# Signs kept on chip as two-channel 16-bit words, with the convolution's planes formed from them twice

## What was changed

Channel c and channel c + 128 of a pixel lie side by side as two bytes of a 16-bit word. ScalarE writes the signs as bytes, VectorE turns them into words (one bitwise pass) that stay on chip for all images, and VectorE makes the four planes from words with three 16-bit passes, in the first stretch and again in the second. Two planes come from one pass over 1024 elements. GpSimd makes no planes. Each plane byte carries an offset (8), whose share of the convolution is measured once by 48 matmuls with one column and put into the bias of ScalarE's copies. The plane scratch in HBM goes; z is stored in full. The result is one VectorE pass that leaves its sum, for both output halves; the squares are ScalarE's for both halves. In the tail 20 images' z is resident by then and 12 come through a ring (before: 16 kept, 5 loaded late, 11 through the ring).

```diff
@@ the planes before
-        def transform(eng, plane, par):
-            d = [img[:, par, :, 1:1 + H, k:k + W - 1:2] for k in range(4)]
-            left, right, op = ((d[0], d[2], ALU.subtract), (d[1], d[2], ALU.add),
-                               (d[2], d[1], ALU.subtract), (d[1], d[3], ALU.subtract))[plane]
-            return eng.tensor_tensor(v8[:, par, plane, :, 1:1 + H, :], left, right, op, saturate=False)
@@ storage
-        v8 = sb("v8", [P, 2, PLANES, KT, HP, WJ], fp8, b2)
-        zc = sb("zc", [P, KEPT, N], fp32)
+        v_outer = sb("v_outer", [P, 2, HP, 2, WJ], u16)
+        v_inner = sb("v_inner", [P, 2, 2, HP, WJ], u16)
+        words = sb("words", [P, B, WORDS], u16)
+        late_x = words.ap().rearrange("p b n -> p (b n)").bitcast(fp32).rearrange("p (a n) -> p a n", n=N)
@@ sync: first stretch
-                    if par == 0:
-                        eng.dma_start(z_dram[b, 0], zb[:, par, 0]).then_inc(z_stored[par], 16)
-                    else:
-                        eng.dma_start(z_dram[b].rearrange("k p n -> p k n"), zb[:, par]).then_inc(z_stored[par], 16)
-                if in_batch(b - 1, 0, B - 3):
-                    wait_alone(eng, v_dve, 2 * b)
-                    wait_alone(eng, v_pool, 2 * b)
-                    eng.dma_start(v_dram[b - 1], v8[:, 1 - par].rearrange("p a k h w -> p (a k h w)").bitcast(u8)).then_inc(
-                        v_stored[1 - par], 16)
+                    eng.dma_start(z_dram[b].rearrange("k p n -> p k n"), zb[:, par]).then_inc(z_stored[par], 16)
@@ sync: second stretch
-                def next_v(i, b, r):
-                    if half == 0 and in_batch(i + 4):
-                        wait_alone(eng, conv_done[1], PLANES * (i + 1))
-                        load_v(b - 4, r)
+                    if half == 0:
+                        load_z(b - 4 if i + 4 < B else ring_images[r], r, int(i + 4 >= B))
+                        if b - 2 in first_unread:
+                            load_late_x(first_unread.index(b - 2))
@@ gpsimd
-                    for plane in POOL_PLANES:
-                        transform(eng, plane, 1 - par).then_inc(v_pool, 1)
...
+                eng.tensor_tensor(mm[:, 0], m_part[0], m_part[1], ALU.add).then_inc(uv_ready[half], 1)
+                eng.tensor_tensor(mm[:, 1], m_part[0], m_part[1], ALU.subtract).then_inc(
+                    uv_ready[half], 1)
@@ scalar
-                    eng.activation(mm[:, m], banks[PLANE_ORDER[m]], ACT.Copy).then_inc(m_copied[half], 1)
+                eng.activation(m_part[m], banks[PLANE_ORDER[m]], ACT.Identity, bias=m_bias[:, half, m:m + 1],
+                               scale=M_F).then_inc(m_copied[half], 1)
+            def square(half, i, b):
...
+                eng.activation(squared[:, :], s_all[:, b], ACT.Square, bias=pivot[:, half, 0:1],
+                               accum_out=squares[:, half, b]).then_inc(squares_ready[half], 1)
+                        eng.activation(raw8[:, par, :, first:first + WJ, o],
+                                       zb[:, par, o].rearrange("p (r j q) -> p r j q", j=WJ, q=2)[:, :, :, q],
+                                       ACT.Sign, bias=c0[:, o:o + 1]).then_inc(sign_ready, 1)
@@ vector
-                for e in range(2):
...
-                for h in range(NH):
-                    eng.bn_stats(stats1[:, NH * b + h], s_all[:, b, h * HALF:(h + 1) * HALF]).then_inc(conv_stats, 1)
+                eng.scalar_tensor_tensor(
+                    s_all[:, b].rearrange("p (n e) -> p e n", e=2), psum[:, bank + 2:bank + 4], M_F,
+                    mm[:, :], op0=ALU.mult, op1=ALU.add,
+                    accum_out=sums[:, half, b]).then_inc(s_ready[half], 1)
+            def make_words(b, par):
+                wait_alone(eng, sign_ready, 4 * (b + 1))
+                eng.tensor_scalar(words[:, b], raw[:, par], 0x0707, WORD_ZERO * 0x0101, ALU.bitwise_and,
+                                  ALU.bitwise_xor).then_inc(words_ready, 1)
+            def make_planes(b, slot):
+                rows = words[:, b].rearrange("p (r n) -> p r n", n=2 * RUN)
+                runs = words[:, b].rearrange("p (u n) -> p u n", n=RUN)
+                even, odd = rows[:, :, 0:WJ], rows[:, :, RUN + 1:2 * RUN]
+                eng.scalar_tensor_tensor(v_inner[:, slot, 0, 1:1 + H], even, float(PLANE_ZERO * 0x0101 - 2 * WORD_ZERO * 0x0101),
+                                         odd, op0=ALU.add, op1=ALU.add).then_inc(plane_ready, 1)
+                eng.scalar_tensor_tensor(v_inner[:, slot, 1, 1:1 + H], odd, float(PLANE_ZERO * 0x0101), even,
+                                         op0=ALU.add, op1=ALU.subtract).then_inc(plane_ready, 1)
+                eng.scalar_tensor_tensor(v_outer[:, slot, 1:1 + H].rearrange("p r q j -> p (r q) j"), runs[:, :, 1:RUN],
+                                         float(PLANE_ZERO * 0x0101), runs[:, :, 0:WJ],
+                                         op0=ALU.add, op1=ALU.subtract).then_inc(plane_ready, 1)
@@ vector: the order of a turn of the first stretch
+                if in_batch(b):
+                    for i in range(4):
+                        z_part(i)
+                if in_batch(b - 2):
+                    results(0, b - 2, b - 2, 4)
+                if in_batch(b):
...
+                    make_words(b, par)
+                    wait_alone(eng, words_ready, b + 1)
+                    wait_count(eng, conv_done[0], PLANES * (b - 1))
+                    make_planes(b, par)
@@ vector: the second stretch
+                    if half == 0 and in_batch(i + 2):
+                        wait_alone(eng, conv_done[1], PLANES * (i + 1))
+                        make_planes(b - 2, (r + 1) % 2)
+                    if half == 0:
+                        results(1, i, b, 4 * (r % 2))
@@ tensor
+            for half in range(KT):
+                for a in range(PLANES):
+                    for c in range(KT):
+                        for dy in range(3):
+                            last = eng.matmul(K_SUM[:, half, a:a + 1], wu[:, c, dy, a, half * P:(half + 1) * P],
+                                              tens8[:, 0:1], start=(c == 0 and dy == 0), stop=(c == KT - 1 and dy == 2))
+            def moving(slot, a, dy, c):
+                if a in (0, 3):
+                    return outer8[:, slot, dy:dy + H, int(a == 0), :, c]
+                return inner8[:, slot, a - 1, dy:dy + H, :, c]
...
+                    if i < 2:
+                        wait_alone(eng, m_copied[half], 2 * before + i + 1)
+                    elif i == 2:
+                        wait_alone(eng, s_ready[half], before + 1)
+                    if i < 3:
+                        wait_alone(eng, plane_ready, 3 * made - 2 + i)
-                if in_batch(b - 2):
-                    conv(0, v8[:, par], b - 2, [psum[:, 4 + a] for a in range(PLANES)], b - 3)
-            b1_turns(eng, turn_b1, B + 1)
+                if in_batch(b - 1):
+                    conv(0, 1 - par, b - 1, plane_banks(4), b - 2, b)
+            b1_turns(eng, turn_b1, B)
```

More of the change, by code:

```diff
@@ L38 @@
 u8 = mybir.dt.uint8
+i8 = mybir.dt.int8
 i16 = mybir.dt.int16
+u16 = mybir.dt.uint16
 ALU = mybir.AluOpType
@@ L59 @@
 PLANE_ORDER = (1, 2, 0, 3)
[L60 to L63, removed]
+HP = H + 2
+WORD_ZERO = 4
+RUN = WJ + 1
+WORDS = H * 2 * RUN
+PLANE_ZERO = 8
+LATE_Y, LATE_X = 3, 17
+RINGED = B - LATE_Y - LATE_X
 WEIGHT_STEPS = 14
@@ L74 @@
 WY_F = 1.0 / (Y_S * WW_S)
+U_S = 2.0**7
+M_F = 2.0**9 / U_S
 def wait_count(eng, sem, value):
@@ L142, in build @@
         mean_y = sb("mean_y", [P, 2], fp32)
[L143 to L146, removed]
+        sums = sb("sums", [P, KT, B, 1], fp32)
+        squares = sb("squares", [P, KT, B, 1], fp32)
+        pivot = sb("pivot", [P, KT, 2], fp32)
+        squared = stats_y.ap().rearrange("p a s -> p (a s)").bitcast(bf16)[:, 0:N]
+        tens = sb("tens", [P, 4], u8)
+        kfold = sb("kfold", [P, KT, PLANES + 2], fp32)
+        m_bias = sb("m_bias", [P, KT, 2], fp32)
         aggr = sb("aggr", [P, KT, 2], fp32)
@@ L152, in build @@
         c1 = sb("c1", [P, KT], fp32)
-        sb("align_gap", [P, 1120], u8)
+        sb("gap", [P, 32], u8)
         xb = sb("xb", [P, 2, KT, N], fp32)
@@ L158, in build @@
         yb = sb("yb", [P, 2, 2, N], fp16, b1)
-        img = sb("img", [P, 2, KT, HP, WP], fp8, b1)
+        raw = sb("raw", [P, 2, WORDS], u16, b1)
         b1.close()
[L162 to L165, removed]
+        late_y = sb("late_y", [P, LATE_Y, N], fp32)
+        sb("gap1", [P, 256], u8)
+        m_second = sb("m_second", [P, HALF], fp32)
+        sb("gap2", [P, 832], u8)
         pa = ExitStack()
@@ L249, in build @@
         z_stored = [sem(f"z_stored{i}") for i in range(2)]
-        v_stored = [sem(f"v_stored{i}") for i in range(2)]
-        z_kept, v_dve, v_pool = sem("z_kept"), sem("v_dve"), sem("v_pool")
+        words_ready, plane_ready = sem("words_ready"), sem("plane_ready")
+        k_done, m_bias_ready = sem("k_done"), sem("m_bias_ready")
```

(195 more changed lines are left out.)

144 lines of the change are left out of this document (44 added, 100 removed).

## What the kernel has to compute

```python
# layer 0
g_x, theta_x, phi_x = conv1x1(xf, Wg, bg), conv1x1(xf, Wth, bth), conv1x1(xf, Wph, bph)
f = einsum('bnc,bcm->bnm', theta_x.T, phi_x)
y = softmax(f, -1) @ g_x.T
wy = conv1x1(y.T, Ww, bw)
z = batch_norm(wy, gamma, beta) + x          # statistics over all images
# layer 1
a  = sign(z)                                  # forward value of the binary activation
bw = alpha * sign(w)                          # alpha = mean |w| per output channel
y  = conv3x3(a, bw, padding=1)
out = batch_norm(y, gamma1, beta1) + z        # statistics over all images
```

## The kernel as it stood

| what | value |
|---|---|
| median of 3 runs | 1558.05 us (1554.75 to 1559.35) |
| the profiled execution's own time | 1556.84 us |
| its span in the profile | 1555.0 us |
| mean granted TensorE clock | 0.968 of full speed |
| PE busy | 1393.4 us (90%) |
| DVE busy | 1353.8 us (87%) |
| ACT busy | 1107.5 us (71%) |
| POOL busy | 808.0 us (52%) |
| DMA | 374.74 MB, mean 241 GB/s |

### Profiler output for the unedited kernel

One profiled execution on the slowest core, in us unless ns is written; L12 is line 12 of the kernel. 1 busy time (PEld: TensorE's weight loads), 2 busy tenths in 40 slices (PEclk: granted clock), 3 DMA queues, 4 the chain that ended last, 5 costly groups with the idle time before them and its releaser, 6 DMA issues.

```text
span 1555.0 us, 31057 instructions
## 1 busy us (share of the span) xinstructions
PE 1393.4 (90%) x9100; PEld 819.2 (53%) x9100; DVE 1353.8 (87%) x2100; ACT 1107.5 (71%) x1628; POOL 808.0 (52%) x584
## 2 busy tenths in 40 slices
PE   6999999999999999999999998688888888999930
PEld 3666666666666666666666665433333333444410
DVE  5888999898899899989989998698889898778877
ACT  5888888888888888888888777345555655444437
POOL 4443454454345345444434442168988888666620
PEclk9999999999999999999999999889999999999975
DMA  6988988888888888898888999679988997899989
GB/s 200 186 204 209 220 206 209 213 203 212 215 211 207 206 220 208 208 215 199 213 215 210 223 219 223 162 247 311 300 307 302 317 302 258 275 306 315 312 303 368
DMA packets 660741, 374.74 MB, mean 241 GB/s; under 512 B 606304, under 2 KB 607200, under 8 KB 660448
## 3 DMA queue, kind: packets, MB, share of 16 engines
q1 hardware_dynamic: 660704, 374.28, 87.7%
HBM read 131.01 MB, written 92.21 MB: 144 GB/s over the span
## 4 chain that ended last, share of the span: by engine, by line
PE 56%; DVE 14%; DMA 10%; issue 8%; POOL 7%; ACT 3%; SPq 1%; DVEq 1%; POOLq 0%; ACTq 0%
PE psum L986 19%; PE psum L912 12%; PE psum L914 11%; PE psum L913 11%; DMA v_scratch<-v 7%; POOL mm L497 5%; DVE v L294 3%; DVE zb L843 3%; POOL mm L496 2%; PE psum L958 2%; DVE s_all L815 1%; DVE p L716 1%; DMA pT<-p 1%; DVE p L712 1%; DMA out<-zb 1%
## 5 line engine op out<-in xcount | busy, mean ns | idle before, releaser
L712 DVE TENSOR_SCALAR_CACHE_REDUCE p<-psum 128x1024 f32<-128x1024 f32 x256 | 312.4, 1220 | 78.5 <-PE psum L986 78.3
L986 PE MATMUL psum<-tp 128*128 128x512 f16 x1536 | 373.8, 379 | 4.3 <-POOL tp L466 4.1
L716 DVE SCALAR_TENSOR_TENSOR p<-p,rden 128x1024 bf16<-128x1024 f32 x256 | 362.4, 1416 | 4.3 <-ACT p L547 3.8
L571 ACT ACTIVATE p<-psum,shift 128x1024 f32<-128x1024 f32 x256 | 284.7, 1112 | 88.7 <-DVE p L712 88.0
L547 ACT ACTIVATE p<-p,rden 128x1024 f16<-128x1024 f32 x256 | 293.9, 1148 | 72.1 <-DVE rden L695 70.9
L480 POOL TENSOR_TENSOR y<-y 128x256 f16<-128x256 f32 x128 | 97.3, 760 | 450.1 <-DVE y L726 450.1
L912 PE MATMUL psum<-pT,g 128*128 128x256 f16 x1024 | 279.0, 272 | 22.0 <-issue 19.9
L914 PE MATMUL psum<-pT,g 128*128 128x256 f16 x1024 | 279.1, 273 | 0.0
L913 PE MATMUL psum<-pT,g 128*128 128x256 bf16 x1024 | 279.0, 273 | 0.0
L1055 PE MATMUL psum<-v,wu 128*128 128x512 fp8e4 x1152 | 257.0, 381 | 4.6 <-DVE s_all L811 4.3
L986 PEld LDWEIGHTS psum<-tp 128*128 128x128 f16 x1536 | 147.6, 98 | 163.4 <-POOL tp L466 4.6
(11 more groups left out here) (126 smaller groups left out, 2385.4 us busy)
## 6 DMA issues: line engine op xcount, KB each, us to landing
xb<-x SPq DMA_DIRECT2D x32, 1024.0 KB, 7.1
out<-zb SPq DMA_DIRECT2D x64, 512.0 KB, 4.9
x<-x SPq DMA_DIRECT2D x31, 1024.0 KB, 5.9
xb<-z_scratch SPq DMA_DIRECT2D x43, 512.0 KB, 6.5
y_scratch<-y SPq DMA_DIRECT2D x32, 512.0 KB, 2.9
yb<-y_scratch SPq DMA_DIRECT2D x32, 512.0 KB, 9.1
z_scratch<-zb SPq DMA_DIRECT2D x16, 1024.0 KB, 9.7
v_scratch<-v SPq DMA_DIRECT2D x30, 544.0 KB, 9.7
```

The source lines that it names most:

```text
L571: eng.activation(p32[:, t % 2], S[t % 2].rearrange("p a n -> p (a n)"), ACT.Exp, bias=shift[:, t % 2:t % 2 + 1], scale=SCORE_F, accum_out= ...
L712: eng.tensor_scalar(p32[:, t % 2], S[t % 2].rearrange("p a n -> p (a n)"), -SCORE_F, None, ALU.mult, ALU.min, accum_out=shift[:, t % 2:t % ...
L716: eng.scalar_tensor_tensor(p16_lo[:, nt % RING], p32[:, nt % 2], rden[:, nt % 2:nt % 2 + 1], p16[:, nt % RING, 0], op0=ALU.mult, op1=ALU.s ...
L986: last = eng.matmul(S[t % 2][:, h], tp16[:, par, 0, stat, rows], tp16[:, par, 1, mov, h * HALF:(h + 1) * HALF], start=(stat == 0 and mov = ...
```

## Measured

New time over old: 1.0305, so slower.

The changed kernel took 1606.63 us (median of 4 runs, 1602.8 to 1607.6) against 1558.7 us for the kernel before on the same chips. The ratio is 1.0305, with a 95% interval of 1.0277 to 1.0333: slower by 3%, where 1538 us (1506 to 1575) had been forecast.

The account below looks back on a forecast made before the run. VectorE was taken to bound the first stretch (9.3 us an image), TensorE the second (5.1). Terms -31 - 9 + 20 + 4 - 4 = -20 us gave 1538 us, range 1506 to 1575.

Parts of the forecast that it names:

- VectorE bounds the first stretch before, TensorE the second: Kernel before: VectorE's 9.3 us an image sets the first convolution stretch, TensorE's 5.1 us of matmuls the second.
- The planes at 2.7 us: Both stretches: VectorE's 16-bit plane passes estimated at 2.7 us an image from 32-bit rows of 0.736 and 1.2 to 1.5.
- The first stretch, 8.3 us a turn and -40 us: First stretch: VectorE's turn falls from 9.3 to 8.3 us with waits, -31 us over 33 turns, and -9 for pipeline.
- The words pass: First stretch: VectorE's one pass making words, estimated at 0.7 us an image.
- the merged result: Both stretches: the result as one VectorE pass, estimated at 1.35 us an image.
- The turn of pipeline: First stretch: one turn of pipeline less gives -9 us.
- The second stretch, 5.75 us a turn and +20 us: Second stretch: remaking planes makes VectorE the bound, about 5.75 us a turn against 5.1, giving back +20 us.
- The 1.5 us taken for the z addition: Second stretch: the 1.5 us term in VectorE's sum 2.7 + 1.35 + 1.5 = 5.6 us.
- Head +4 and tail -4: First stretch's head: one-column matmuls and small steps add about 4 us; tail: fewer loads give about -4.
- The transfers that buy nothing of their own: Both stretches: plane stores and loads vanish, but another engine bounds, so their bytes only buy freedom from waits.
- The way to the other side: Both stretches: shifted 16-bit runs as slow as byte transforms, planes 4.7 us, turns +2 us, near 1620 us; slower 0.22.

## Looking back

### Why the prediction was wrong

**The main cause of the measured +48 us: VectorE's new plane passes meet GpSimd's additions and stand still.** The change put three 16-bit plane passes an image on VectorE, in both convolution stretches, and left GpSimd two additions an image that run at the same time. A plane pass takes 0.69, 0.69 and 1.21 us by itself; two of the three in each turn take about 1.07 us more, so the planes cost about 4.7 us an image instead of 2.6. With GpSimd's additions cut from 512 columns to 8 and all else left, the kernel took 1503.56 us instead of 1606.63, and the three passes 0.69, 0.69 and 1.22. By the same run the change without the stalls would have been faster than the kernel before by about 3.5%, though not with the additions free of charge: moved to VectorE, out of the critical loop, they gave 1559.88 us, level with before (1.0025, 1.0009 to 1.0041). That the stall comes from both engines' reads of SBUF and not from something else that the two share, no run isolates.

The Trainium skill states this, in "SBUF — State Buffer", section "Who interferes with whom": a VectorE instruction with two SBUF inputs contends with a GpSimd instruction that reads SBUF, one with at most one SBUF input outside the two-port modes doesn't. This case's traces agree on both: the plane passes go from 0.69 to 1.76 us, while the z pass, which reads PSUM and one SBUF operand, never took more than 0.740 us in 124 passes from 1020 us on in the kernel before, with GpSimd busy beside it.

Step by step:

- **VectorE bounds the first stretch before, TensorE the second: right in kind.** VectorE's 9.3 us of work ruled a first-stretch turn (9.55 from image to image), TensorE's 5.1 the second. But 2.2 us of those 9.3 were stalls too: with GpSimd's two transforms cut to one row, VectorE's own fell from 2337 to 1244 ns each and the old kernel took 1507.86 us (less work for GpSimd included).
- **The planes at 2.7 us, "by the two-operand 32-bit rows": the step that failed.** 2.7 is right for the passes alone (2.6) and wrong beside GpSimd (4.7). Of the rows it was taken from, the 0.736 us one is the z pass, which reads one operand from PSUM, where the matmuls write, and from 1020 us on never took more than 0.740; the plane passes read both operands from SBUF. The trace before held the sign: the byte transform on VectorE took from 1214 to 2936 ns at a median of 2908, and one and the same fp32 addition of 128x1024 from 1206 to 2058 ns, but 1225 in the tail, where GpSimd was idle, and 1214 to 1228 all through the kernel in which VectorE does the two additions just ahead of the result. Such a spread in one group was a neighbour here, and its mean no price.
- **The first stretch, 8.3 us a turn and -40 us (-31 by shorter turns, -9 by one turn of pipeline less): measured 9.71 steady and -3.4 us.** The words pass came cheaper (0.44 us for 0.7), the merged result as priced (1.29 for 1.35); 2.1 us of stalls took the gain. Without them the turn was 8.0. The turn of pipeline was mis-sized as well: from the last image's first z pass to the constants it took 19.1 us against 21.4, -2.3 instead of -9.
- **The second stretch, 5.75 us a turn and +20 us: measured 6.81 and +49.8 us; the sign was right by luck.** VectorE did become the bound, but by the stalls and not by the work that was summed. With the plane passes there cut to one row the kernel took 1556.09 us, and with the additions cut to 8 columns and the planes remade in full the stretch took 166.1 us, 2.3 less than before, at TensorE's pace. So VectorE's unstalled work fits under TensorE's 5.1 us, and the whole +49.8 needs the stalls. The 1.5 us taken for the z addition was a stalled mean too: it takes 1.22 in the changed kernel.
- **Head +4 and tail -4: +5.5 and -1.1.** The head can't be told from its scatter; the tail's gain was a quarter of the forecast.
- **The transfers that buy nothing of their own: not tested alone.** 16.7 MB less were moved, and the DMA share of the second stretch fell from 0.92 to 0.54. But the plane stores would have been in the way of a faster first stretch: when GpSimd's transforms were cut in the kernel before, VectorE waited 43.6 us for them.
- **The way to the other side**, planes at 4.7 us because shifted 16-bit runs are slow, and a time near 1620 us, came near the size (4.7, 1607 us) and missed the cause. The nearness is luck in part: 2 us more in each of some 65 turns adds 130 us to the forecast's sum, near 1668 us and not 1620. And the same passes over the same runs take 0.69 and 1.21 us when GpSimd is idle. The row behind it, the byte transform's 2.3 us, was itself a stalled one.

A second result belongs to the order of work. With the additions on VectorE just ahead of the result pass, the stalls were gone and the kernel took 1589.58 us, its first stretch still 314, because they lengthened the loop of z passes, result, the third plane's matmuls and the next 1x1 matmuls; with the same two passes behind the planes it took 1559.88 us at 8.77 us a turn. Its second stretch stayed at 200.9 us, because there VectorE carries planes and additions, 6.37 us a turn against TensorE's 5.1.

### What to carry to other kernels

Before work is priced on VectorE, look at the shortest and the longest of one group and not at its mean, and ask what GpSimd does beside it: here each plane pass that began while a GpSimd addition ran cost 1.07 us more of VectorE's time. Giving such small work to an idle GpSimd can cost the busy engine more than doing it there (two stalls of 1.07 us against two passes of 0.6). Where work is moved onto the bounding engine, put it where no other engine waits for what comes behind it.

### What the runs showed of the hardware

- The stall comes once for a GpSimd addition and does not grow with VectorE's pass: +1.07 us on 512 elements (0.69 to 1.76) and on 1024 (1.21 to 2.28), +1.08 on 16 (0.16 to 1.25).
- The loss goes both ways: GpSimd's 512-column addition takes 1.27 us alone and 1.56 to 2.32 beside two-operand passes of VectorE.
- The times add up as if the two engines took turns, a whole instruction each; this is an inference from the timeline, and no run shows it apart. A plane pass begun at 1199.90 us kept its 0.69, and the addition begun at 1200.16 took 1.56 us, its own 1.27 and 0.29 more. The plane pass begun at 1200.51, behind that addition, took 1.76 us and ended 0.55 after it. The next addition, begun at 1201.68, took 1.71 us, 0.44 over its own length. The fp32 addition of the kernel before shows a partial case: begun at 1399.88 us, 0.74 behind a GpSimd addition of 1.27, it took 1.62 us, 0.40 over its own 1.22. By this reading a pass pays for what is left of the addition that it meets, however short it is itself.
- fp8 operands read at a step of two bytes cost VectorE nothing extra: 1024 elements in 1.21 to 1.31 us once GpSimd was out of the way, against 1.22 for 1024 16-bit elements. That TensorE reads its moving fp8 operand at a step of two bytes cost nothing either: 379 ns in the records before and after, and 12 plane matmuls in a row in 2.75 us after.
- One bitwise pass over 1088 16-bit elements took 0.44 us, less than half of the time per element of the two-operand passes.
